# A linear-attention and mixture-of-experts layer: the last norm without its mean, the last sums on TensorE

### What is the reference?

```python
x = x + _layernorm(attn(_layernorm(x)))        # linear attention, 16 heads, elu + 1
x = x + _layernorm(ffn(_layernorm(x)))         # the last norm

# ffn: xf are the tokens
out = _swiglu(xf, sWg, sWu, sWd)               # shared expert, 128 -> 256 -> 128
for e in range(8):                             # two experts of eight per token
    out = out + w[:, e:e + 1] * _swiglu(xf, Wg[e], Wu[e], Wd[e])
```

### Which lines change?

Taking the mean over its columns off each row of a down weight makes each row of every product with it have mean zero. GpSimd does so once, for the shared down weight and for the 16 blocks of the experts' (`centre`): a tree of adds, a scaling by 1/128, a subtraction, in place. The sum of shared and routed rows then has mean zero, and the last norm needs the variance only. The shift of x1, which was folded into the last norm's shift, is now added to x1 itself on ScalarE (`x1_of`, 64 operations, at the places given in `X1_TILES` and `X1_OF_SLOT`).

For batches 5, 6 and 7 the sums are made by TensorE: three products with the identity in one PSUM bank per half batch, the shared rows first, then each of the pair (`sum_routed`). ScalarE squares them out of PSUM and sums along the row with its accumulator output (`squares`); VectorE makes the inverse root and scales and adds x1 in one operation per tile, reading PSUM (`c_out`). Batches 0 to 4 keep their sums on VectorE; their norm is a scaling on ScalarE alone, and the add stays. The results come in another order, which the stores follow.

```diff
-C_GROUPS = ((0, 1, 8), (1, 2, 8), (3, 2, 8), (5, 2, 6), (7, 1, 4))
+C_GROUPS = ((0, 1), (1, 2), (3, 2))
+C_OUT_AT = 3
+STORES = (0, 1, 2, 5, 3, 6, 4)
+X1_TILES = {2: range(0, 2), 3: range(2, 5), 4: range(5, 6), 5: range(6, 8)}
+X1_OF_SLOT = {5: range(0, 2), 6: range(2, 3), 7: range(3, 4), 8: range(4, 5), 9: range(5, 6), 10: range(6, 7), 11: range(7, 8)}
-C_NORM_FROM = {0: 68}
+C_NORM_FROM = {0: 67}
+SUMMED = B - 3
...
+        def sum_banks(b):
+            return ((bank_g[1], bank_t[0]), (bank_g[0], bank_p[0]), (bank_h[0], bank_p[1]))[b - SUMMED]
...
@@ SyncE: stores in the order in which results come
-            for b in range(STORED_FIRST, B - 1):
-                store(b)
+            for i, b in enumerate(STORES):
+                store(b, i)
...
@@ GpSimd: after the constants, before the first scatter
+            def centre(blocks):
+                part, width = halves[:, 0:blocks.shape[1], :], E // 2
+                link(g.tensor_tensor(part, blocks[:, :, 0:width], blocks[:, :, width:E], ALU.add))
+                while width > 1:
+                    width //= 2
+                    pool.wait_ge(setup, n[0])
+                    link(g.tensor_tensor(part[:, :, 0:width], part[:, :, 0:width], part[:, :, width:2 * width], ALU.add))
+                pool.wait_ge(setup, n[0])
+                link(g.tensor_scalar(part[:, :, 0:1], part[:, :, 0:1], 1.0 / E, None, ALU.mult))
+                pool.wait_ge(setup, n[0])
+                g.tensor_tensor(blocks, blocks, part[:, :, 0:1].to_broadcast(list(blocks.shape)), ALU.subtract).then_inc(centred, 1)
+            pool.wait_ge(sw_loaded, 16 * 3)
+            centre(swdn_blocks)
             pool.wait_ge(ew_loaded, 16 * (4 + NE))
+            pool.wait_ge(centred, 1)
+            centre(wdn_blocks)
...
@@ TensorE: waits, and the sums behind the last down product
+                    if first:
+                        pe.wait_ge(centred, 1)
                     pe.wait_ge(shid_sb, of(m, 4, 2 * half + 2))
...
+            pe.wait_ge(centred, 2)
             for s in range(MIX, PLAIN_STEP):
                 mixed(s)
...
+            def sum_routed(b):
+                for h in range(2):
+                    mm(sum_banks(b)[h][:, :], ident[:, :], kept(b, (NT + 4 * h) * E, (NT + 4 * h + 4) * E), start=True, stop=False)
+                for h in range(2):
+                    if b == B - 1 and h:
+                        pe.wait_ge(pair_in_2, 16)
+                    else:
+                        pe.wait_ge(pair_in[b % SLOTS_C], 16 * (b // SLOTS_C + 1))
+                    for c in range(2):
+                        last = mm(sum_banks(b)[h][:, :].rearrange("p (t n) -> p t n", n=E), ident[:, :], pair(b)[:, 4 * h:4 * h + 4, c, :], start=False, stop=c == 1)
+                    last.then_inc(tail_ps, 1)
+            pe.wait_ge(sy_sb, 2 * B)
+            for b in range(SUMMED, B):
+                sum_routed(b)
...
@@ ScalarE
+            def x1_of(k, tiles):
+                act.wait_ge(u_dve, k + 1)
+                for t in tiles:
+                    x1 = kept(k, t * E, (t + 1) * E)
+                    ins = A(x1, x1, ACT.Identity, bias=kept(k, 2 * NT * E + t, 2 * NT * E + t + 1))
+                if t == NT - 1:
+                    ins.then_inc(x1_shifted, 1)
...
-                        ins = A(y, y, ACT.Identity, bias=shift[:, g % 2, at], scale=r_c[:, g % 2, at])
+                        ins = A(y, y, ACT.Copy, scale=r_c[:, g % 2, at:at + 1])
...
+            def squares(b):
+                i = b - SUMMED
+                place = hid_s[:, i, :, :] if i < 2 else act_s[:, :, :]
+                for h in range(2):
+                    act.wait_ge(tail_ps, 2 * i + h + 1)
+                    for t in range(4):
+                        ins = A(place[:, h, t * E:(t + 1) * E], sum_banks(b)[h][:, t * E:(t + 1) * E], ACT.Square, accum_out=sq[:, i, 4 * h + t:4 * h + t + 1])
+                ins.then_inc(sq_done, 1)
...
-            for g in range(len(C_GROUPS)):
+            act.wait_ge(hid_sb, PLAIN + UNITS - PLAIN_UNIT)
+            for g in range(2):
                 for _ in early_norm[g] if g in early_norm else c_norm(g):
                     pass
+            squares(SUMMED)
+            last_norm = c_norm(2)
+            for _ in range(NT):
+                next(last_norm)
+            squares(SUMMED + 1)
+            for _ in last_norm:
+                pass
+            squares(SUMMED + 2)
...
@@ VectorE: c_scale loses mean and shift, last_sums and c_norm go
+            def c_out(b, r, y_of, tiles=range(NT)):
+                dv.wait_ge(x1_shifted, b + 1)
+                for t in tiles:
+                    x1 = kept(b, t * E, (t + 1) * E)
+                    ins = v.scalar_tensor_tensor(out=x1, in0=y_of(t), scalar=r[:, t:t + 1], in1=x1, op0=ALU.mult, op1=ALU.add)
...
+                ins.then_inc(res_ready, 1)
...
+                outs = itertools.chain(c_group_out(0), c_group_out(1))
+                for _ in outs:
                     yield
...
+                outs = c_group_out(2)
+                for i in range(3):
+                    r, var = r_t[:, i, :], ve[:, i % 2 * NT:i % 2 * NT + NT]
+                    dv.wait_ge(sq_done, i + 1)
+                    c = inc(v.tensor_scalar(var, sq[:, i, :], 1.0 / E, LN_EPS, ALU.mult, ALU.add))
+                    wait(c)
+                    for at, _ in enumerate(rsqrt(r, var, nt_[:, i % 2 * NT:i % 2 * NT + NT])):
+                        if at == C_OUT_AT and 0 < i:
+                            next(outs)
+                        yield
+                    if i < 2:
+                        yield from c_out(SUMMED + i, r, summed(SUMMED + i))
+                for h in range(2):
+                    yield from c_out(B - 1, r_t[:, B - 1 - SUMMED, :], summed(B - 1), range(h * NT // 2, (h + 1) * NT // 2))
```

More of the change, by code:

```diff
@@ L1096, in step @@
                         xn_of(s + 1, 1 - par, XN_TILES[stage])
+                    if has(k) and stage in X1_TILES:
+                        x1_of(k, X1_TILES[stage])
                     if has(k) and stage == EXP_AT:
@@ L1821, in unit, with c_sums @@
                 hidden(slot_of(n))
-            def c_sums(g):
-                first, batches, _ = C_GROUPS[g]
+            def c_sums(first, batches, st):
                 for b in range(first, first + batches):
@@ new lines, in c_var @@
+            def c_var(var, st):
+                z = NT * (st.shape[1] // NT)
+                sums, gap = sum_r[:, 0:z], gap_r[:, 0:z]
+                wait(c_last[0])
+                inc(v.scalar_tensor_tensor(out=sums, in0=st[:, :, 2], scalar=E * LN_EPS, in1=st[:, :, 5], op0=ALU.add, op1=ALU.add))
+                c = inc(v.tensor_tensor(gap, st[:, :, 1], st[:, :, 4], ALU.subtract))
+                yield
+                wait(c)
+                c = inc(v.scalar_tensor_tensor(out=gap, in0=gap, scalar=0.25, in1=gap, op0=ALU.mult, op1=ALU.mult))
+                yield
+                wait(c)
+                c = inc(v.scalar_tensor_tensor(out=var, in0=sums, scalar=1.0 / E, in1=gap, op0=ALU.mult, op1=ALU.add))
+                yield
+                wait(c)
@@ L1863, in c_scale @@
-                c = inc(v.scalar_tensor_tensor(out=z, in0=mean_r[:, 0:n_t], scalar=-0.5, in1=r, op0=ALU.mult, op1=ALU.mult))
-                yield
-                wait(c)
-                z = z.rearrange("p (b t) -> p b t", b=batches)
-                v.tensor_tensor(z, keep[:, first:first + batches, 2 * NT * E:KEEP], z, ALU.add).then_inc(rc_ready, 1)
-                yield
-            def c_norm(g):
-                first, batches, act_tiles = C_GROUPS[g]
-                dv.wait_ge(rc_ready, g + 1)
-                for h in range(batches):
-                    for t in range(act_tiles, NT):
-                        y = kept(first + h, (NT + t) * E, (NT + t + 1) * E)
-                        at = slice(h * NT + t, h * NT + t + 1)
-                        inc(v.tensor_scalar(y, y, r_c[:, g % 2, at], shift[:, g % 2, at], ALU.mult, ALU.add))
@@ L1889, in _ @@
             st_of = [st_c, st_r[0]]
-            c_last = [0, 0]
-            last_g = len(C_GROUPS) - 1
+            c_last = [0]
             def last_stage():
-                yield from c_sums(0)
-                for g in range(C_HELD):
-                    sums = c_sums(g + 1) if g + 1 < C_HELD else iter(())
-                    adds = c_add(0, n[0]) if g == C_HELD - 1 else iter(())
-                    for i, _ in enumerate(c_scale(g)):
+                yield from c_sums(*C_GROUPS[0], st_of[0])
+                for g in range(len(C_GROUPS)):
+                    sums = c_sums(*C_GROUPS[g + 1], st_of[(g + 1) % 2]) if g + 1 < len(C_GROUPS) else nothing()
+                    for _ in c_scale(g):
```

108 lines of the change are left out of this document (37 added, 71 removed).

### Where does the old version spend its time?

The page is one execution under the profiler, slowest core; times in us unless marked ns, Lnnn a source line. Parts: engine busy times, 40 slices in busy tenths (PEclk is TensorE's granted clock), DMA queues, the critical chain, the costliest instruction groups (busy, mean ns, idle before and its releaser), DMA issues.

```text
span 516.6 us, 9625 instructions
## 1 busy us (share of the span) xinstructions
PE 431.8 (84%) x2578; PEld 347.9 (67%) x2578; DVE 340.0 (66%) x1560; ACT 273.6 (53%) x629; POOL 267.4 (52%) x325
## 2 busy tenths in 40 slices
PE   5876989789799999998999999879996799989000
PEld 5645667476687878787878787765895699977000
DVE  7697797977785298539744965564372123199997
ACT  5453565566455574656456643646443254535753
POOL 4000017265475147735772677477777777766400
PEclk9997999999999999999999999999999699999655
DMA  7872001041433323451344225531664767794663
GB/s 235 274 280 82 2 6 59 29 128 58 133 103 113 113 75 97 121 158 60 98 141 134 86 76 153 147 117 60 188 209 138 213 201 204 234 417 148 221 251 122
DMA packets 41562, 73.44 MB, mean 142 GB/s; under 512 B 8771, under 2 KB 23622, under 8 KB 40486
## 3 DMA queue, kind: packets, MB, share of 16 engines
q1 hardware_dynamic: 32870, 54.07, 33.7%
q0 software_dynamic: 8640, 18.76, 10.1%
HBM read 45.41 MB, written 27.39 MB: 141 GB/s over the span
## 4 chain that ended last, share of the span: by engine, by line
PE 52%; DVE 25%; POOL 6%; issue 6%; DMA 5%; ACT 3%; SPq 2%; DVEq 0%; POOLq 0%
PE bank_h L909 7%; PE bank_g L884 7%; PE bank_h L884 6%; POOL slots_dram L655 5%; PE bank_g L892 3%; PE bank_h L892 3%; PE bank_h L919 3%; PE bank_t L813 2%; PE bank_p L884 2%; DMA slots_dram<-u_rows,slot_i 2%; PE bank_p L701 2%; DVE keep L1404 2%; DVE st_r L1290 2%; DVE keep L1886 2%; DVE hid_s L1370 2%
## 5 line engine op out<-in xcount | busy, mean ns | idle before, releaser
L655 POOL DMA_INDIRECT slots_dram<-u_rows,slot_i x128 | 123.2, 963 | 158.7 <-DVE u_rows L1542 122.2
L665 POOL DMA_INDIRECT routed_dram<-pair_rows,yi x142 | 138.3, 974 | 52.7 <-issue 36.1
L1370 DVE TENSOR_TENSOR hid_s<-act_s,bank_h 128x512 f32<-128x512 f32 x68 | 46.4, 682 | 83.7 <-PE bank_h L884 57.3
L884 PE MATMUL bank_h<-xbT,wgu_slots 128*128 128x256 f32 x224 | 59.5, 389 | 8.5 <-DVE hid_s L1370 8.5
L909 PEld LDWEIGHTS bank_h<-wdn,hid_s 128*128 128x128 f32 x408 | 54.1, 194 | 16.6 <-issue 15.0
L1139 ACT ACTIVATE pair_rows<-bank_h,yw 128x128 f32<-128x128 f32 x102 | 31.9, 364 | 62.6 <-PE bank_h L909 62.4
L884 PE MATMUL bank_g<-xbT,wgu_slots 128*128 128x256 f32 x224 | 59.1, 387 | 2.3 <-DMA wgu_slots<-wgu_dram 1.1
L909 PE MATMUL bank_h<-wdn,hid_s 128*128 x408 | 55.2, 279 | 4.0 <-DVE hid_s L1370 2.4
L1051 ACT ACTIVATE act_s<-bank_g 128x512 f32<-128x512 f32 x68 | 40.5, 595 | 26.4 <-PE bank_g L884 14.0
L884 PEld LDWEIGHTS bank_h<-xbT,wgu_slots 128*128 128x128 f32 x224 | 42.1, 192 | 18.2 <-DVE hid_s L1370 12.8
L884 PEld LDWEIGHTS bank_g<-xbT,wgu_slots 128*128 128x128 f32 x224 | 38.7, 193 | 6.8 <-issue 2.2
(11 more groups left out here) (315 smaller groups left out, 934.5 us busy)
## 6 DMA issues: line engine op xcount, KB each, us to landing
wgu_slots<-wgu_dram SPq DMA_DIRECT2D x71, 256.0 KB, 2.6
wgu_slots<-slots_dram SPq DMA_DIRECT2D x36, 144.0 KB, 2.3
xb<-slots_dram SPq DMA_DIRECT2D x35, 144.0 KB, 2.8
keep<-in_L_attn_x SPq DMA_DIRECT2D x8, 512.0 KB, 4.0
work<-routed_dram SPq DMA_DIRECT2D x4, 1024.0 KB, 7.3
out_dram<-keep SPq DMA_DIRECT2D x7, 512.0 KB, 2.6
routed_dram<-pair_rows,yi POOLq DMA_INDIRECT x142, 2.6
wgu_dram<-keep SPq DMA_DIRECT2D x2, 1024.0 KB, 7.6
```

The source lines that it names most:

```text
L655: g.indirect_dma_start(slots_dram, bass.IndirectOffsetOnAxis(ap=slot_i[k % 2][:, c * NT + t:c * NT + t + 1], axis=0), u_row[k % 2][:, t, : ...
L665: g.indirect_dma_start(routed_dram, bass.IndirectOffsetOnAxis(ap=yi[:, h % (2 * YB), at:at + 1], axis=0), yb[h % YB][:, at, :], None).then ...
L884: last = mm(bank[:, c * W:(c + 1) * W], w_unit(n)[:, which * INTER + c * P:which * INTER + (c + 1) * P], xbT[:, n % RING, :], start=True, ...
L1370: v.tensor_tensor(hid[:, k % RING, :], act_g[k % (RING if k >= PLAIN else 2)], up_bank(k)[:, :], ALU.mult).then_inc(hid_sb, 1)
```

### What were the times without the change?

| | us |
|---|---|
| median of 3 runs (lowest to highest) | 518.85 (517.92 to 522.02) |
| the profiled execution, its time | 518.35 |
| its span, first to last instruction | 516.6 |
| TensorE busy | 431.8 |
| VectorE busy | 340.0 |
| ScalarE busy | 273.6 |
| POOL busy | 267.4 |

### What was expected?

It took the last 34.4 us as bounded by VectorE, TensorE being busy 48.7 of 50 us in the steady stretch. 516.6 - 8.2 + 1.0 = 509.4 span, plus 1.75 outside it: 511.2 us, 1.5% faster; range 507.5 to 518.0.

### Did it help?

The kernel now needs 0.54% less time.

| | before | after |
|---|---|---|
| median, us (lowest to highest, 20 runs each) | 519.97 (517.92 to 525.95) | 517.86 (514.2 to 523.48) |
| ratio after / before | | 0.9946 [0.9921, 0.9971] |
| the profiled execution: span, mean granted clock of TensorE | 516.6, 0.950 | 516.5, 0.964 |

The kernel is faster by 0.5%. I had said 1.5%, and gave a chance of 0.67 to more than 1%. The end is shorter by more than forecast, and nearly all of it is lost again ahead of the end.

The account below looks back on a forecast made before the run.

Parts of the forecast that it names:

- Centring on POOL: Early steps: GpSimd centres the weights in an estimated 10 us while idle; cost taken as 0, bound 0 to 2.2 us.
- End, gain 8.2: Stretch after the last down product: sums on TensorE, squares and norms on ScalarE shorten the end from 516.6 to 508.4.
- the square, 0.38 forecast: End, ScalarE: each of 24 squares from PSUM with accumulator output takes 0.38 us, bounds 0.27 and 0.57.
- VectorE's end at 506.2: End: if the squares are free of overhead, VectorE takes over as the bound and the end is 506.2.
- The likeliest error that I named: End: the price of the square; 0.1 us in it is 2.4 us of the end.
- x1 shifts, 1.0 (0 to 3.5): Body: 64 new ScalarE operations cost 1.0 us, in the first four steps, nothing in a mixed step; bounds 0 and 3.5.
- the squares rival: End: squares at 0.57 us each make ScalarE end later, 518.6 or half way 514.9; chance of 513.7 to 520: 0.20.
- TensorE at half clock: End: the clock falls as down products end, 18 calls at 1.71 take 30.8 us, total 524.1; chance 0.05.
- The body: Steps before the end: ScalarE's 64 tiles delay Silu, 12 us, ending at 522 to 524; chance 0.08.
- the sign that I had named, down products later than 483: Last unit: down products later than 483 instead of about 481 would show the forecast wrong through the body.

Follow-up runs that it names:

- 9: Changed kernel with routed centring started later, last x1 tile of each mixed step one slot earlier, dummy matmuls in two TensorE waits: 508.13 us, ratio 0.9768.
- kernel 1: Changed kernel without the centring on GpSimd, x1 shifts kept: 510.74 us, ratio 0.9827.
- kernel 7: Changed kernel without the centring and without the 64 x1 shifts: 513.28 us, ratio 0.9836.
- the probe: Kernel before, plus eight GpSimd 128x2048 multiplications behind its last VectorE instruction, each beside one VectorE instruction of another form: those took 0.29 to 3.20 us.
- experiment 3: Changed kernel with the centring moved from GpSimd to ScalarE, as row sums by accumulator output and shifts: 511.8 us, ratio 0.985.

### Why was the prediction wrong?

**The step that failed is "Centring on POOL. ... I take 0".** The centring cost 7.3 us ahead of 141 in the changed kernel's trace, and put alone into the kernel before it cost 1.4%, 7.4 us. My bound, 0 to 2.2, was too narrow in both its parts. I took contention as a halved rate, so that only VectorE's large two-input work counted, the residual at 36.22; I called the rest "small". But a small instruction waits for the end of GpSimd's just as a large one does: 2.29, 1.11, 0.54, 0.31 and 3.16 us in step 0, 6.5 over their usual times. And I counted only tensors with two SBUF inputs, where the costliest, `kvm`, has one. It stood on the path: attention waits 3.45 for it, and the loss was never given back. The estimate of 10 us for the work itself was low (10.2 and 4.2 in two pieces), and that cost nothing. The page of the Trainium skill that I cited (GPSIMD Engine Reference, Key points) speaks of contention, and names VectorE's two-port mode beside the two-input forms, which I left out. The Trainium skill's page SBUF — State Buffer ("SBUF: two separate sides"), which I didn't weigh, names the lock, and by it I should have gone through every VectorE instruction from 23 to 33 us.

**End, gain 8.2: too small, 11.0.** Right: the last down product is followed by TensorE without a gap at clock 1.00, 0.86 per call; `Copy` tiles 0.30 apart (16 in 4.78; forecast 0.295); no table load ahead of a square; VectorE's chain 0.2 apart, the outputs 8 in 2.2, the inserted add 1.0. Mis-sized: the square, 0.38 forecast, 0.25 measured (0.26 and an accumulator read of 0.20 that overlap; the next begins 0.25 after the first), below my lower bound of 0.27. That is 1.0 per batch and turned the end over to VectorE, with TensorE's last sum level with it; I had priced VectorE's end at 506.2, a gain of 10.4. The likeliest error that I named was this price, and it was the smaller one.

**x1 shifts, 1.0 (0 to 3.5): measured 0.9** as drift, three times 0.3 in the mixed steps, but elsewhere: I had put it into the first four steps and nothing into the mixed ones. The last tile stands on ScalarE ahead of the Exp table load, on the chain (the edit in 9 removes the drift). What the shifts cost ahead of 141 can't be read: kernel 1, which has them, stands at -1.5 there, kernel 7, which doesn't, at +1.8.

**Luck.** The measured 517.86 stands just inside my range (507.5 to 518.0) and in the bracket of the squares rival (513.7 to 520). Neither was earned: the end came out 2.8 better than forecast and the body 9.9 worse. In the sum I also set 511.2, counted from an execution that lay 0.5 below its median, against that median; like against like it is 1.4%, not 1.5%.

**Rivals.** "Squares bound the end" (0.20) is refuted in its price (0.25 a square, not 0.57), though they are level with VectorE. "TensorE at half clock" (0.05) didn't happen in the end of the changed kernel's trace. In four other kernels' traces the clock fell there for a few microseconds, and the end stretch was longer by 1.7 to 2.9 us in three of them (3.1 in the fourth, which has the doubled squares too) instead of some 13. It also struck at a place that I hadn't looked at, near 350, for 1.8. "The body" (0.08) came true in the size of its loss, 10.9 us where I had 12, and by the sign that I had named, down products later than 483, but by another mechanism. The three rivals were one engine each; the one that decided joined two engines which share no data.

### What carries over to other kernels?

Work put on an idle GpSimd is not free because GpSimd is idle: list every VectorE instruction that runs at that time, by its form and not by its size, and price each form that waits at the rest of the GpSimd instruction beside it. Move such work to where VectorE reads PSUM or stands idle, cut it into pieces, or give it to ScalarE. And after a change that adds or moves a TensorE wait, read the granted clock behind it: near 350 a few matmuls that nobody reads, fitted to the wait, went with a clock that held, at no cost, while too many at the end (4.18 us in a wait of 2.4) became the delay.

### What did the runs show of the hardware that I had not expected?

- A `tensor_scalar` with one SBUF input waits for GpSimd (3.08 to 3.13 us in the probe, where the `kvm` form takes 0.23 without GpSimd), also with constants; `bn_stats` from SBUF does not (0.29), nor does a two-tensor form with one side in PSUM (0.29).
- GpSimd's `tensor_tensor`, a multiplication, took 4.50 us at 128x2048 in the probe, which is also the figure of the Trainium skill for an add (GPSIMD Engine Reference, Performance versus the Vector engine); the centring's subtraction of a broadcast column took 3.64 at the same size.
- A ScalarE activation of 128x128 with an accumulator output shows as two instructions that overlap; from one such pair to the next it is 0.25 us with the source in PSUM and 0.29 with it in SBUF (experiment 3).
